# A table of shifts in the common order of a decoder's attention units and expert passes

## The diff under test

Each segment's place gets an amount from a new table added before the sort, by name and unit (or pass); a tuple gives one amount for each of a segment's 12 tiles or 4 groups. No instruction's work changes. The order of the list changes, and with it which `work` bank a segment gets.

```diff
--- before.py
+++ after.py
@@ -93,12 +93,62 @@
     return JOBS * k + (2 if k >= 4 else 0)
 
 
+MOVED = {
+    "CK": {10: 3.78},
+    "ES": {0: 0.83},
+    "EV": {2: -0.2},
+    "EY": {2: -0.2},
+    "H0": {0: 2.0, 9: -2.33, 10: 1.32},
+    "H1": {0: 1.15, 2: -0.61, 4: 0.78, 6: -1.61, 9: -2.54, 10: 1.11, 12: -0.28},
+    "H2": {0: 1.0, 3: -1.2, 8: -0.4, 9: -3.53, 11: -1.2, 12: -1.41},
+    "KC": {6: -0.2, 8: -1.24, 10: -0.21, 12: -1.95},
+    "KS": {1: -3.28, 5: -0.41},
+    "L1": {13: 2.81, 14: 1.07},
+    "L2": {4: 1.33, 13: 1.33, 14: 0.97},
+    "L3": {0: 0.88, 3: 2.9, 7: 2.26, 9: 2.75},
+    "LD": {6: 0.67, 9: -5.91},
+    "MT": {2: -0.28, 3: 0.6, 13: 0.33, 14: -0.76},
+    "N": {1: -0.49, 5: 0.82, 6: (0, 0, 0, 0, 0, 0, 0, 0, 0, 0.18, 0.18, 0.18), 7: 0.35, 13: (0, 0, 0, 0, 0, 0, 0, 0, -0.39, -0.39, -0.39,
+        -0.39)},
+    "PV": {0: (0.0, 0.0, -0.2, 0.0), 1: (0.0, 0.0, 0.0, -0.45), 6: -0.21, 9: (-0.27, 0.0, -2.16, 0.0), 11: (-0.77, 0.65, 0.0, 0.0), 12:
+        (-1.04, 0.23, 0.23, 0.23), 13: -0.75},
+    "QC": {4: 1.14, 13: 1.22},
+    "QS": {1: -3.28, 3: -0.15, 5: -1.4, 7: -0.99, 9: -0.99, 11: -1.02},
+    "R2": {4: 1.73, 13: 1.33, 14: 1.07},
+    "R3": {3: 3.21, 7: 2.26},
+    "RT": {4: 2.71, 12: 2.21, 13: 0.29},
+    "SC": {4: 1.14, 13: 1.22, 15: 0.55},
+    "SK": {5: -1.04},
+    "SQ": {3: -1, 5: -0.41},
+    "T": {3: 0.59, 4: (-0.55, -0.55, -0.55, -0.55, -0.55, -0.55, -0.86, -1.13, -1.13, -1.13, -1.13, -1.13), 6: (-0.52, -0.52, -0.52,
+        -0.52, -0.52, -0.52, -0.52, -1.49, -1.49, -1.49, -1.49, -1.49), 7: -0.67, 8: -1.12, 9: -0.52, 10: -0.52, 12: (0.0, 0.0, 0.0, 0.0, 0.0,
+        0.0, 0.0, 0.0, -0.28, -0.28, -0.28, -0.09), 15: -0.8},
+    "VC": {13: 2.44},
+    "WO": {0: 0.88, 2: 0.36, 3: 3.21, 7: 2.26, 9: 0.15},
+    "XA": {15: -3.27},
+    "XC": {4: 1.14, 8: -0.23, 10: -1.06},
+    "XL": {2: 3.19, 3: -0.56, 7: -0.06, 9: -4.79},
+    "XR": {4: 2.71, 6: 0.18, 8: -0.1, 10: 1.4, 13: 0.29, 14: 0.17},
+    "XS": {4: 2.71, 6: 0.18, 8: -0.39, 10: 0.1, 13: 0.29, 14: 0.27},
+    "XT": {0: 0.28, 1: 1.71, 4: -1.06, 6: -2.4, 7: -0.4, 8: -5.24, 9: -0.4, 14: -1.09, 15: -1.29},
+    "Y2": {0: 0.88, 2: -0.25, 3: 3.21, 7: 2.26, 9: 0.15, 11: -0.19},
+    "YA": {0: 0.88, 1: -0.45, 3: 2.77, 4: 0.19, 6: -0.96, 7: 1.82, 9: 0.15, 11: -0.64},
+    "YB": {0: 0.88, 3: 3.21, 4: 0.19, 7: 1.82, 9: -0.12, 11: -0.64, 12: -0.24},
+}
+
+
+def moved(name, k, n):
+
+    by = MOVED.get(name, {}).get(k, 0)
+    return by[n] if isinstance(by, tuple) else by
+
+
 def in_order():
 
     plan = []
 
     def add(slot, name, k, n=0):
-        plan.append((slot, len(plan), name, k, n))
+        plan.append((slot + moved(name, k, n), len(plan), name, k, n))
 
     last = len(UNITS) - 1
     for k, (layer, b) in enumerate(UNITS):
```

## The program it belongs to

```python
x = _layernorm(x + attn(x))            # 16 heads of 16, keys of the last 64 places
x = _layernorm(x + xattn(x, ctx))      # 16 heads, causal, relu on q, k, v; own layer norm on out + q
gate, idx = top_k(softmax(x @ w_router), 2)
expert_in = einsum('gtec,gth->egch', dispatch, x)
h = relu(einsum('egch,ehf->egcf', expert_in, wi))          # 256 -> 1024
y = einsum('gtec,egch->gth', combine, einsum('egcf,efh->egch', h, wo))
x = _layernorm(x + y)
```

## The kernel as it stood

| | before |
|---|---|
| median of 3 runs | 584.28 us (583.17 to 585.57) |
| profiled execution, own time | 583.68 us |
| its span in the trace | 581.8 us |
| PE / DVE / ACT / POOL busy | 504.2 / 334.3 / 211.7 / 150.2 us |
| mean granted TensorE clock | 0.967 of full speed |

### Its profile

One profiled execution on the slowest core, in us unless ns is written; L12 is line 12 of the kernel. 1 busy time (PEld: TensorE's weight loads), 2 busy tenths in 40 slices (PEclk: granted clock), 3 DMA queues, 4 the chain that ended last, 5 costly groups with the idle time before them and its releaser, 6 DMA issues. The chain is left out here.

```text
span 581.8 us, 12697 instructions
## 1 busy us (share of the span) xinstructions
PE 504.2 (87%) x5028; PEld 391.9 (67%) x5028; DVE 334.3 (57%) x935; ACT 211.7 (36%) x474; POOL 150.2 (26%) x162
## 2 busy tenths in 40 slices
PE   6489888897999899999989798989897999999970
PEld 5256657575676676666766565767686888888860
DVE  2577546766677777778579868756353212242214
ACT  2034443454455445455465444553410101121103
POOL 7010130030040031021213375012026754242440
PEclk9699989999999999999999999999997999999995
DMA  5955342523442443422442427427757644898215
GB/s 160 210 135 139 119 130 63 141 74 83 123 116 77 108 112 81 132 84 73 112 120 75 137 76 210 157 58 288 217 181 228 190 52 47 263 292 263 25 16 152
DMA packets 69383, 77.39 MB, mean 133 GB/s; under 512 B 24094, under 2 KB 62621, under 8 KB 66252
## 3 DMA queue, kind: packets, MB, share of 16 engines
q1 hardware_dynamic: 51880, 37.12, 25.4%
q10 hardware_dynamic: 11300, 34.16, 17.3%
q0 software_dynamic: 6144, 5.29, 5.5%
HBM read 38.74 MB, written 13.74 MB: 90 GB/s over the span
## 5 line engine op out<-in xcount | busy, mean ns | idle before, releaser
L971 DVE TENSOR_REDUCE negm<-nat 128x4 f32<-128x512 f32 (+2 forms) x192 | 119.9, 641 | 67.5 <-PE nat L549 64.8
L794 ACT ACTIVATE probs<-byk 128x512 f32<-128x512 f32 (+1 forms) x192 | 105.6, 563 | 98.9 <-PE byk L549 84.4
L549 PE MATMUL nat<-arena 96*128 96x128 bf16 (+2 forms) x512 | 72.0, 243 | 0.0
L549 PE MATMUL byk<-arena 99*128 99x128 bf16 (+2 forms) x512 | 70.6, 239 | 0.0
L549 PEld LDWEIGHTS byk<-arena 99*128 99x128 bf16 x512 | 45.1, 98 | 16.9
L549 PEld LDWEIGHTS nat<-arena 96*128 96x128 bf16 x512 | 45.9, 100 | 15.7 <-issue 1.8
L1247 POOL TENSOR_TENSOR resk<-fk,parts_k 128x512 f32<-128x512 f32 x8 | 9.3, 1159 | 153.8 <-ACT fk L729 104.9
L545 PE MATMUL nat<-window_q,identb 128*128 128x384 bf16 (+1 forms) x96 | 34.6, 361 | 12.0 <-DMA arena<-parts_k 7.1
L676 PE MATMUL work<-woT,arena 128*128 128x160 f32 x256 | 40.3, 312 | 3.1 <-issue 2.5
L676 PEld LDWEIGHTS work<-woT,arena 128*128 128x128 f32 x256 | 36.7, 196 | 5.1 <-issue 4.4
L676 PE MATMUL work<-yn_T,arena 128*128 128x160 f32 x256 | 38.9, 304 | 0.8
(11 more groups left out here) (189 smaller groups left out, 869.2 us busy)
## 6 DMA issues: line engine op xcount, KB each, us to landing
arena<-parts_q SPq DMA_DIRECT2D x96, 128.0 KB, 2.5
arena<-in_ffn_wi ACTq DMA_DIRECT2D x12, 1024.0 KB, 5.5
arena<-in_ffn_wo ACTq DMA_DIRECT2D x12, 1024.0 KB, 8.5
arena<-parts_k SPq DMA_DIRECT2D x93, 128.0 KB, 2.5
expert_x<-ranked ACTq DMA_DIRECT2D x4, 650.0 KB, 5.1
xres<-in_x ACTq DMA_DIRECT2D x8, 256.0 KB, 4.2
token_y<-xres SPq DMA_DIRECT2D x8, 256.0 KB, 2.8
xres<-token_y SPq DMA_DIRECT2D x8, 256.0 KB, 3.6
```

What stands on the lines that cost most here:

```text
L549: last = nc.tensor.matmul(bank[:, i * w:(i + 1) * w], lhsT, rhs, start=False, stop=(i == heads - 1), skip_group_check=True)
L794: nc.scalar.activation(dst, src, ACT.Exp, scale=0.25).then_inc(exp_ready, 1)
L971: V.tensor_reduce(dst, src, AX, ALU.max, negate=True).then_inc(nat_free[job % 2], 1)
```

## Measured

Faster: a run takes 4.1% less time than it did.

The median fell from 584.12 to 561.03 us (4 runs each); the ratio is 0.9593, 95% interval 0.9561 to 0.9624. The profiled execution after took 561.55 us, its span is 559.8 us.

The account below looks back on a forecast made before the run. TensorE was taken to bound the kernel where the change acts, from 36 to 445 us. Half of 14.1 us plus 3 us, some 10 us, less about 2 us gave 584.3 - 8 = 576 us, 8 times in 10 between 565 and 588.

Parts of the forecast that it names:

- The bound: From 36 to 445 us TensorE is busy 366.1 of 409 us; a better order can give back at most 42.9 us.
- The sum: Half of 14.1 us plus 3 us, some 10 us, less about 2 us: 584.3 - 8 = 576 us.
- 14.1 us of waits for segments reached too early: TensorE waits: normalised-output transposes 5.7 us, maxima's transfer 3.5 and mp 2.6, split-of-K bank 2.3; half taken as gain.
- 3 us for the score tiles: Tile waits for maxima (9.0 us) and exponentials (4.3 us), the pace of two banks each, shrink by say 3 us.
- 2 us for new waits: About 2 us taken off the gain for new waits that the moved segments meet.
- those rows: Rows 2, TensorE's waits: the curable ones of 14.1 us, and score tiles' waits for maxima, 9.0, and exponentials, 4.3 us.
- The passes: Passes 4 to 15: H0, H1, H2, XT shifts worth nothing, under 2 us to win, unless expert inputs or weights come late.
- The way to the other side: Early segment holds a work bank or VectorE piece precedes maxima; 19 waits lengthen half a microsecond each: 594 us; slower: 0.20.
- its exception: Later passes' shifts are worth nothing only as long as no expert input or weight comes late.

## Looking back

### Why the prediction was right in its direction and wrong in its size

**The main cause.** The kernel fell from 584.1 to 561.0 us because TensorE, which walks a fixed list, reaches fewer segments whose input another engine has not delivered: in the stretch of the attention units and the first passes its idle time fell from 42.9 to 24.5 us. Where a wait was followed in the traces, the order on the engine that delivers decided it, VectorE in each case, and not TensorE's alone: a segment moved on its own ends up behind an unmoved neighbour there. With one kind of segment moved alone (those behind the attention scores, the score tiles, those ahead of them, the expert passes) the kernel gained 0.3, 0.8, 0.3 and -0.1%, and with all of them 4.1%. With the 55 shifts behind the scores left out it was at 0.977 of the time before, and with six of these put back at 0.965. The six change nothing in TensorE's own order; on VectorE they turn round two orders, so that one norm stands behind the transpose of a pass's input and another behind the parts of the maxima, and TensorE's waits there fell from 2.9 us to none and from 2.67 to 0.58 us. The table also gives 36 of the 210 segments that use a work bank another bank. That is not the whole of the cause: the six norms (1.2%) and the 25 score-tile shifts alone (0.8%) change no bank.

**The bound.** The forecast said that TensorE bounds the stretch from 36 to 445 us and that an order can give back at most its 42.9 us of idle time there. The gain did come from that stretch, all 23 us of it, but only 18.4 us of it was idle time in the profile. The other 4.6 us was time in which TensorE counted as busy: the same matmuls took 361.5 instead of 366.1 us. So idle time was no upper bound. Two groups of matmuls, which had run at half clock behind waits that went, gave 3.6 us: the query projections (17.3 to 15.5 us) and the products behind the wait ahead of pass 4 (13.0 to 11.2 us). But the kernel after ran at half clock from 62 to 67 us, where the kernel before did not. By the granted clock in slices of 1 us, half speed cost an estimated 5.0 us of this stretch before and 4.7 us after, so the clock explains next to nothing of the 4.6 us as a balance, and what does was not shown.

**The sum, the step that failed.** The forecast took 14.1 us of waits for segments reached too early, halved them to 7 us, added 3 us for the score tiles and took off 2 us for new waits. The 14.1 us became 9.0 us, 5.1 us less: the transposes of the normalised output gave 4.5 us and the split of K 2.3 us, but the transfer of the maxima cost 2.7 us more. The tiles gave 13.3 - 7.2 = 6.1 us, twice the 3 us, so nearly half of their waits was not a fixed pace of two banks. The largest error was what the sum put at nothing without a reason: the idle time outside those rows, 42.9 - 14.1 - 13.3 = 15.5 us, fell by about 7 us, with 2.1 us ahead of the query projection of unit 4 and 2.5 us ahead of pass 4 among it. Together 5.1 + 6.1 + 7 = 18 us of idle time and 4.6 us of busy time, against 8 us forecast.

**The passes.** The forecast held the shifts of H0, H1, H2 and XT in passes 4 to 15 to be worth nothing. It read this from the stretch from 445 us on, which had under 2 us of idle time. There the shifts did not win but cost: new waits of 0.7, 2.0 and 1.5 us came, idle time rose from 1.8 to 4.4 us, and the stretch went from 111 to 112 us. One shift did win: the wait of 2.5 us for pass 4 ended at 441.8 us, just ahead of that stretch. It came from VectorE's list, where the routing of the second group stood ahead of the pass's input. From 371 to 445 us, around it, the kernel won 7.7 us, a third of the whole. With the passes' shifts alone the kernel did not change (1.0008): that wait was gone, but XT of pass 1, moved later, fell behind an unmoved norm (2.8 us), the wait for the maxima of unit 15 grew from 1.05 to 2.7 us, and two later passes waited 2.2 and 1.1 us.

**The way to the other side.** The forecast said that a segment moved early holds a bank, or that a VectorE piece ahead of the maxima lengthens the tiles' waits, to 594 us. The kernel did not go that way as a whole, but parts of it did. In the whole table the transpose for pass 8, moved earlier by 5.24 places, held up VectorE for 9.8 us until its input came; the segment behind it, which empties a bank, came late, and TensorE idled 2.0 us. The forecast had named a late expert input as its exception. With only the shifts behind the scores, the waits for maxima grew from 9.0 to 10.1 us and those for exponentials from 4.3 to 5.1 us, and of the gain 0.3% was left; which neighbours made them grow was not followed.

**What stays open.** Which of the many neighbour pairs make the rest of the dependence, between the segments ahead of and behind the scores above all, was not isolated; only the two pairs of the six norms were, together. No run parts the order from the banks for the other shifts, and none leaves the passes' shifts out.

The Trainium skill, "PSUM — Partial Sum Buffer", section "Engine vs sequencer instructions", calls the queues of ScalarE, VectorE and GpSimd "strict FIFO". The trace agrees for VectorE: with the shifts behind the scores left out, the transpose of pass 1 ran at 397.57 us, behind a norm that had first sat 1.26 us waiting, and directly behind the scaling of pass 0 once that norm was moved. The Trainium skill, "Perfetto Trace Analysis", section "Identifying the Most-Contended Engine", says that busy time of matmuls is a poor measure of how near TensorE is to its peak. The trace agrees: 504.2 us became 498.7 us for the same 5,028 matmuls.

### What to carry to other kernels

Where all engines walk one list, a place is an order on every engine at once: look, for each wait of the bounding engine, at what stands ahead of the awaited instruction on the engine that delivers it, and move that neighbour too. A segment moved ahead of its own input holds up all that stands behind it on its engine. Do not judge shifts one kind at a time; judge them by stretch of the list, since shifts within a stretch can need each other (those behind the scores gave 0.3% alone and 1.8% in company), while the first half of the list kept its gain by itself. In a forecast, add up all of the idle time and allow for the busy time behind it, instead of picking the waits whose cure one can name.

### What the runs showed of the hardware

An idle stretch of TensorE can cost more than its length. The 2.14 us ahead of the query projection of unit 4 were followed by matmuls that took 417 instead of 384 ns on average over all 64 of that line, and in the run without the shifts behind the scores the granted clock was 0.87 and 0.79 in the two 10 us stretches around a wait of 2.9 us, against 1.00 in both with that wait gone. From 398 to 404 us, right behind that wait, it was 0.50, half of full speed (1.2 of 2.4 GHz).

The length of a wait alone did not tell whether the clock fell. In the kernel before, waits of 2.14 and 2.48 us were followed by 0.53 (82 to 85 us) and 0.50 (442 to 445 us), but waits of 2.25 and 2.50 us, which ended at 145.0 and 332.6 us, by 1.00 over the next 4 us. One wait of 1.89 us, the same in two kernels, was followed by 0.50 from 326 to 329 us in one and by 1.00 in the other.
